# Arrival of gathered rows counted by half ring groups in a four-layer graph network kernel

## The diff under test

Each ring group has two semaphores for arrived rows in place of one, the first four gathers count on one and the last four on the other. The relay of SyncE and the scaling of ScalarE raise `arrived` once for each half. `need` in the step tables counts half groups (the chunk's number shifted by 2 and not by 3). TensorE reads the need of the fourth and of the eighth step of a group and waits for each ahead of that half's matmuls. The other readers of `need` are adapted: the semaphores that they wait on rise by two for a group.

```diff
-        gathered = [sem(f"rows_gathered{k}") for k in range(LAP)]
+        gathered = [[sem(f"rows_gathered{k}{h}") for h in range(2)] for k in range(LAP)]
...
                 def groups(i, ks):
                     for k in ks:
-                        sp.wait_ge(gathered[k], 16 * GROUP * ((l - 1) * groups_of[k] + i + 1))
-                        sp.sem_inc(arrived, 1)
+                        for h in range(2):
+                            sp.wait_ge(gathered[k][h], 16 * HALF * ((l - 1) * groups_of[k] + i + 1))
+                            sp.sem_inc(arrived, 1)
...
-                        sp.wait_ge(fields_out, 2 * (LAP * (i - 1) + k + 1))
+                        sp.wait_ge(fields_out, 4 * (LAP * (i - 1) + k + 1))
...
                 def scale(i, k):
-                    act.wait_ge(gathered[k], 16 * GROUP * ((l - 1) * groups_of[k] + i + 1))
-                    for j in range(GROUP * k, GROUP * (k + 1)):
-                        ins = nc.scalar.activation(ring[:, j, 0:D], ring[:, j, 0:D], ACT.Copy,
-                                                   scale=weight[:, ds(GROUP * LAP * i + j, 1)])
-                    ins.then_inc(arrived, 1)
+                    for h in range(2):
+                        act.wait_ge(gathered[k][h], 16 * HALF * ((l - 1) * groups_of[k] + i + 1))
+                        for j in range(GROUP * k + HALF * h, GROUP * k + HALF * (h + 1)):
+                            ins = nc.scalar.activation(ring[:, j, 0:D], ring[:, j, 0:D], ACT.Copy,
+                                                       scale=weight[:, ds(GROUP * LAP * i + j, 1)])
+                        ins.then_inc(arrived, 1)
...
-                            ).then_inc(gathered[k], 16)
+                            ).then_inc(gathered[k][j // HALF], 16)
...
-                step(nc.vector.tensor_scalar(step_int, step_chunk[k], 3, None, ALU.logical_shift_right))
-                step(nc.vector.tensor_scalar(step_need, step_int, 1.0, float(CHUNK_GROUPS), ALU.add, ALU.min))
+                step(nc.vector.tensor_scalar(step_int, step_chunk[k], 2, None, ALU.logical_shift_right))
+                step(nc.vector.tensor_scalar(step_need, step_int, 1.0, float(2 * CHUNK_GROUPS), ALU.add, ALU.min))
...
-                        need = pe.value_load(need_row[n][:, ds(GROUP * g + GROUP - 1, 1)], min_val=1,
-                                             max_val=CHUNK_GROUPS)
                         if l == 0:
+                            need = pe.value_load(need_row[n][:, ds(GROUP * g + GROUP - 1, 1)], min_val=1,
+                                                 max_val=2 * CHUNK_GROUPS)
                             pe.wait_ge(fields_out, 2 * need)
                         else:
-                            pe.wait_ge(arrived, (l - 1) * CHUNK_GROUPS + need)
+                            needs = [pe.value_load(need_row[n][:, ds(GROUP * g + HALF * (h + 1) - 1, 1)], min_val=1,
+                                                   max_val=2 * CHUNK_GROUPS) for h in range(2)]
                         for h in range(2):
                             pe.wait_ge(hots, groups_before(l) + g + 1)
                             if pairs:
                                 pe.wait_ge(added, adds_before(l) + HALF * g + 2 * (h + 1))
                             else:
                                 pe.wait_ge(added, adds_before(l) + GROUP * g + HALF * (h + 1))
+                            if l > 0:
+                                pe.wait_ge(arrived, (l - 1) * 2 * CHUNK_GROUPS + needs[h])
```

More of the change, by code:

```diff
@@ L670, in clear_slots @@
                 nc.scalar.copy(ring[:, GROUP * k:GROUP * (k + 1), D:D + FIELDS],
-                               record[:, ds(GROUP * (LAP * i + k), GROUP), :]).then_inc(slots_ready, 1)
+                               record[:, ds(GROUP * (LAP * i + k), GROUP), :]).then_inc(slots_ready, 2)
             def finish_rows(i, k):
@@ L707, in src_keys @@
             def src_keys(g):
-                need = act.value_load(need_row[1][:, ds(GROUP * g + GROUP - 1, 1)], min_val=1, max_val=CHUNK_GROUPS)
+                need = act.value_load(need_row[1][:, ds(GROUP * g + GROUP - 1, 1)], min_val=1, max_val=2 * CHUNK_GROUPS)
                 act.wait_ge(fields_out, 2 * need)
@@ L853, in copy_fields @@
                         nc.gpsimd.tensor_copy(to[:, ds(GROUP * (LAP * i + k), GROUP)],
-                                              ring[:, GROUP * k:GROUP * (k + 1), D + f]).then_inc(fields_out, 1)
+                                              ring[:, GROUP * k:GROUP * (k + 1), D + f]).then_inc(fields_out, 2)
             pool.wait_ge(psem("rows_added"), 1)
@@ L1130, in expand @@
                 dve.load(slots_r, slot_row[0][:, ds(GROUP * g, GROUP)])
-                need = dve.value_load(need_row[0][:, ds(GROUP * g + GROUP - 1, 1)], min_val=1, max_val=CHUNK_GROUPS)
+                need = dve.value_load(need_row[0][:, ds(GROUP * g + GROUP - 1, 1)], min_val=1, max_val=2 * CHUNK_GROUPS)
                 slots = [dve.snap(slot, min_val=0, max_val=LAP * GROUP - 1) for slot in slots_r]
```

## What the kernel has to compute

```python
# L0: one product and two weighted hops
support = x @ weight
h1 = spmm(edge_row, edge_col, edge_val, support)   # segment_sum(edge_val * dense[edge_col], edge_row)
h2 = spmm(edge_row, edge_col, edge_val, h1)
out = relu(hop_w[0] * h1 + hop_w[1] * h2 + residual)
# L1: three times
agg = segment_sum(h[src], dst) * inv_deg
h = h @ W_self[l] + agg @ W_neigh[l] + bias[l]     # relu but for the last
# L2
h = segment_sum(w[:, None] * x[col], row); h = leaky(h @ W + b)
# L3: 16 relations
msg = einsum('nf,rfo->rno', h, weight)[rel_type, src] * norm * gate
agg = relu(segment_sum(msg, dst))
```

## Where the time went without the edit

| | |
|---|---|
| time, median of 3 | 8934.04 us (8930.39 to 8934.43) |
| profiled execution | 8927.79 us, span 8926.0 us |
| TensorE matmuls busy | 5682.3 us (64%) |
| VectorE busy | 4558.4 us (51%) |
| ScalarE busy | 2185.1 us (24%) |
| GpSimd busy | 5354.5 us (60%) |
| gathers of passes 1 to 5 (L869, `table`) | 3920, 946 ns each |
| gathers of pass 6 (L869, `rel_table`) | 784, 945 ns each |
| matmuls of the steps (L1517) | 11936, two a step; 380 ns median, 792 ns longest |
| granted TensorE clock, mean | 0.828 of full speed |

### Profiler output for the unedited kernel

How to read it: one execution, slowest core, us unless ns; L and a number is a source line. 1 busy time by engine, 2 the same in 40 slices (tenths; PEclk the granted TensorE clock), 3 DMA queues, 4 the chain that set the end, 5 groups by cost and what they waited for, 6 DMA issues and landing times. The chain is left out here.

```text
span 8926.0 us, 120434 instructions
## 1 busy us (share of the span) xinstructions
PE 5682.3 (64%) x21363; PEld 4171.1 (47%) x21388; DVE 4558.4 (51%) x9105; ACT 2185.1 (24%) x5933; POOL 5354.5 (60%) x5953
## 2 busy tenths in 40 slices
PE   6665657856666555565555655552655599976565
PEld 4444436644554444454444544442444444444444
DVE  7656555666666445544455455445333333334444
ACT  2555544433334000020000200001000044433332
POOL 0577760057775677757777577774777600047776
PEclk9988889978888888888888888886777799987777
DMA  2222237643333333333333333333333333433333
GB/s 60 90 106 105 106 129 236 212 151 105 105 105 107 109 105 105 105 99 105 105 105 105 99 105 105 105 105 111 105 105 105 112 134 134 136 118 105 105 105 116
DMA packets 569594, 1019.45 MB, mean 114 GB/s; under 512 B 106357, under 2 KB 393772, under 8 KB 569508
## 3 DMA queue, kind: packets, MB, share of 16 engines
q0 software_dynamic: 263648, 723.34, 26.8%
q1 hardware_dynamic: 294676, 288.31, 9.9%
q10 hardware_dynamic: 11184, 6.83, 0.3%
HBM read 757.50 MB, written 260.58 MB: 114 GB/s over the span
## 5 line engine op out<-in xcount | busy, mean ns | idle before, releaser
L1517 PE MATMUL ps_sum<-ring,onehot 128*128 x11936 | 3749.2, 483 | 2699.5 <-SPq L437 1489.5
L1517 PEld LDWEIGHTS ps_sum<-ring,onehot 128*128 128x128 f32 x11936 | 2891.9, 249 | 3526.0 <-issue 2975.7
L869 POOL DMA_INDIRECT ring<-table,stage x3920 | 3707.0, 946 | 1261.8 <-issue 1151.3
L1213 DVE TENSOR_TENSOR acc<-acc,ps_sum 128x256 f32 x4208 | 1767.1, 420 | 2721.6 <-PE ps_sum L1517 2236.7
L841 POOL DMA_INDIRECT by_src<-ring,stage x784 | 760.8, 970 | 350.8 <-issue 237.8
L869 POOL DMA_INDIRECT ring<-rel_table,stage x784 | 740.8, 945 | 279.3 <-issue 231.7
L652 ACT COPY stage<-D_idx 128x8 int32 (+1 forms) x294 | 57.2, 197 | 2827.2 <-PE ps_sum L1517 2825.6
L1417 PE MATMUL ps_sum<-ring,nhT 128*128 128x512 f32 x1568 | 711.2, 597 | 0.6
L884 POOL COPY acc<-zeros 128x256 f32 (+1 forms) x245 | 103.3, 423 | 996.4 <-ACT nodes L763 706.6
L1464 PE MATMUL ps_sum<-acc,keep 128*128 x1664 | 498.9, 453 | 269.3 <-DVE keep L1126 268.5
L1116 DVE TENSOR_TENSOR onehot<-ps_M,D_key 128x1024 f32<-128x1024 f32 x520 | 631.5, 1215 | 7.3 <-issue 6.7
(11 more groups left out here) (186 smaller groups left out, 3550.1 us busy)
## 6 DMA issues: line engine op xcount, KB each, us to landing
ring<-by_src SPq DMA_DIRECT2D x98, 1056.0 KB, 5.2
rel_table<-onehot SPq DMA_DIRECT2D x392, 256.0 KB, 2.1
ring<-table,stage POOLq DMA_INDIRECT x3920
table<-nt SPq DMA_DIRECT2D x196, 128.0 KB, 1.7
by_src<-ring,stage POOLq DMA_INDIRECT x784, 2.4
ring<-rel_table,stage POOLq DMA_INDIRECT x784
acc<-in_x_dram SPq DMA_DIRECT2D x12, 896.0 KB
hD<-nodes SPq DMA_DIRECT2D x49, 128.0 KB, 1.7
```

Of the source, the lines that this page charges most:

```text
L869: nc.gpsimd.indirect_dma_start(out=ring[:, slot, 0:D], out_offset=None, in_=table, in_offset=bass.IndirectOffsetOnAxis(ap=stage[:, slot:sl ...
L1213: nc.vector.tensor_tensor(a, a, ps_sum[:, of:of + 1, :], ALU.add).then_inc(added, 1)
L1517: ins = nc.tensor.matmul(ps_sum[:, of:of + 1, :], onehot[:, GROUP * (k % 2) + j, :], ring[:, ds(slot, 1), 0:D], start=not (pairs and j % 2 ...
```

## Expected

GpSimd was taken to bound the six gather passes, so only their ends could gain: 8.8 us in four unweighted passes plus 8.6 us in two weighted ones, 17.4 us (0.19%), giving 8917 us, range 8907 to 8928.

## Measured

The kernel needs nearly the same time, 0.15% less.

The changed kernel takes 8920.43 us (median of 20 runs, 8916.65 to 8922.91) against 8933.77 us before (20 runs, 8930.39 to 8937.52). The ratio is 0.9985, with a 95% interval of 0.9978 to 0.9991: faster by 13.3 us. The profiled execution has a span of 8916.1 us against 8926.0.

What follows compares the result with a forecast made beforehand.

Steps and rivals of the forecast that it cites:

- within 0.2%: Whole kernel: the case that its time stays within 0.2% of the kernel before; chance 0.54.
- GpSimd sets the pace of the passes, so finer waits buy nothing inside them: Six gather passes: GpSimd issues a gather every 1.25 us whatever TensorE does; an earlier first half only fills TensorE's idle time.
- the 6.5 us reckoned with: Inside the passes: TensorE's matmuls for a group of eight take some 6.5 us against 10 us of gathers.
- Extra register loads of TensorE and relays of SyncE fit into slack: One more register load on TensorE per step group and one relay on SyncE per chunk group, both in slack.
- The ends of the passes lose one half of matmuls and adds, in the weighted passes half of the scaling as well: Pass ends: only the second half waits for the last arrival; 2.2 us go, in weighted passes also 1.65 us of scaling.
- The backlog of adds: Ends of the two weighted passes: a small backlog, perhaps 0.5 us each, goes.
- Unweighted passes were to gain 2.2 us each, weighted ones 4.3 us, 17.4 us in sum: Pass ends: four unweighted passes gain 8.8 us, two weighted ones 8.6 us; 17.4 us in sum, 0.19%.
- At a clock only a little lower nothing would change: TensorE in the passes: a clock only a little below full would leave the kernel's time as it is.
- a far slower kernel, at 10630 us: Strongest way to slower: TensorE's clock falls, 16 matmuls take 12.7 us against GpSimd's 10 us; slower had chance 0.04.
- The 1700 us: Time added at TensorE's lower clock level over six passes of some 105 groups, giving 10630 us in all.

## Looking back

### Why the prediction was right, and which step of it missed

The main cause of the measured gain is the end of each of the six gather passes: the time from the start of a pass's last gather to the end of its last add fell from 75.95 us to 63.22 us in sum over the six profiled ends, by 12.7 us, and the median time by 13.3 us. With the finer waits taken out of the last step group of each pass alone the kernel took 8935.1 us, against 8931.6 us for the kernel before beside it, no gain at all; with them in the last step group alone it took 8910.5 us. The prediction of 8917 us lay 3.4 us too low, within its range, and "within 0.2%" was its likeliest case and the measured one. That it came so near is in part luck: it left out the lower clock on both sides, 9.5 us in the changed kernel and 4.6 us in the kernel before, and the second made up for half of the first.

- **GpSimd sets the pace of the passes, so finer waits buy nothing inside them.** Right. The six stretches from first to last gather took 5875.4 us before and 5873.4 after, a gather every 1.25 us, while TensorE's waits for rows became twice as many. TensorE had 5.9 us of matmuls for each chunk group of 10 us (3466.9 us over 588 groups), a little less than the 6.5 us reckoned with.
- **Extra register loads of TensorE and relays of SyncE fit into slack.** Right in effect: the six stretches did not grow. No run measured the two costs by themselves.
- **The ends of the passes lose one half of matmuls and adds, in the weighted passes half of the scaling as well.** Right in mechanism. With ScalarE scaling whole groups again, the ends of the weighted passes 1 and 6 went from 11.3 and 12.1 us to 14.4 and 15.4 us, 3.1 and 3.3 us: more than the 1.65 us of scaling that it delays, since the arrival count in halves is also what TensorE's half waits live on. In pass 6 sixteen matmuls (5.40 us) then stood behind the scaling in place of eight (3.77 us). The backlog of adds, put at 0.5 us in each weighted pass, stood in one of them only: from the end of the scaling to TensorE's start it took 1.09 us in pass 6 before and 0.15 after, but in pass 1 0.14 before and 0.26 after.
- **Unweighted passes were to gain 2.2 us each, weighted ones 4.3 us, 17.4 us in sum.** Too much: passes 2 to 5 gained 1.04, 0.73, 1.29 and 2.50 us (5.6 and not 8.8), passes 1 and 6 3.74 and 3.43 us (7.2 and not 8.6). This is the step that was mis-sized. It priced the last eight matmuls at 1.99 us, as the kernel before showed them, where they directly followed other work. Once the first half no longer waits for the last arrival, TensorE has nothing to do for 3 to 4.6 us ahead of the last half, and the eight matmuls then took 3.77, 3.78, 3.51, 3.00, 3.62 and 3.77 us at a granted clock of 0.50 to 0.64 of full speed (1.2 GHz for all or most of them): 21.5 us in place of 11.9, a loss of 9.5 us. The kernel before already had a part of this loss, in passes 1 and 5, whose last sixteen matmuls took 6.34 and 6.25 us where 3.98 is the full clock, 4.6 us together. 17.4 + 4.6 - 9.5 = 12.5 us, against 12.7 measured. The sum is closer than its parts: by the same reckoning pass 1 gained 1.1 us less than it should and pass 6 0.9 us more.
- **At a clock only a little lower nothing would change.** Wrong at the ends. It holds inside a pass, where GpSimd is waited for, but the last half stands behind the last arrival with nothing beside it. With six matmuls of zeros added ahead of each last half, the halves took 1.89 to 1.99 us at a clock of 1.00, the ends of the passes fell by a further 9.3 us, and the kernel took 8908.1 us. The prediction had the lower clock only as a way to a far slower kernel, at 10630 us, with every group of sixteen matmuls at 792 ns each, 12.7 us against the 10 us of eight gathers. That did not occur, the passes kept 5873 us, and the price was too high: the matmuls overlap, and eight of them at a clock of 0.50 took 3.77 us, so sixteen would take some 7.5 us (an estimate from this row), still under 10. The 1700 us also set 10 us against each of 105 step groups, where a pass has only 98 chunk groups of gathers; by 12.7 us a step group it would have been some 2100 us.

The rows of TensorE's clock agree with the Trainium skill, "TensorE: Matmul & The Clock Gate", section "HAM oscillation — how this bites in real kernels": there short bursts of matmuls with waits for transfers between them start at the low clock each time. Here an idle time of 4.30 us ahead of eight matmuls went with 3.51 us for them, one of 1.78 us with 1.99 us. The same page of the Trainium skill says in the section "What's actually happening" that "the default state is throttled, and activity releases the throttle"; the added matmuls of zeros, which raised the clock of the last halves from 0.50 to 0.64 up to 1.00, agree.

What stays open: the 12.7 us come from one profiled execution of each kernel and the 13.3 us from medians, and between the two profiled executions the span fell by 9.9 us only, since the work ahead of, between and behind the passes took 4.8 us longer. Whether that is the change or the scatter of single executions no run settles. Open too is how much of the 6.1 us that whole-group scaling gives back at the ends is in the timed runs, which show 2 to 4 us.

### What to carry to other kernels

When one engine feeds the rest at a fixed pace, a finer arrival count cannot speed up the stretch; it pays once for each drain, that is each end of a pass for which the next stage waits, by the work that no longer stands behind the last arrival. Count the drains, price that work, and price what is left at the clock that TensorE will have after the longer wait: here that took back 9.5 us of a possible 22. If the finer wait is wanted only for the drain, put it only there, or keep TensorE at work until the last rows come; held each against its own runs of the kernel before, these gave 21.1 and 23.5 us where finer waits everywhere gave 13.3.

### What the runs showed of the hardware

- Waiting in smaller pieces changed where the low clock falls. The mean granted clock even rose a little, from 0.827 to 0.830 in 28 runs of the kernel before to 0.832 to 0.836 in 20 runs of the changed one, but the last halves of passes 2, 3 and 6 went from 1.00 to 0.50, 0.55 and 0.50.
- Matmuls of zeros into an unused accumulator kept or raised the granted clock. In pass 3 twelve records of them, 2.75 us, followed a half that took 1.99 us, and the next eight matmuls ran at 1.00 after 1.84 us of idle time; in pass 2 they took 3.92 us behind a half at 0.50 that took 3.77 us, and the next eight ran at 1.00.
- Rows are not there when GpSimd has issued their gather: in passes 2 to 5 TensorE's last half began 4.3 to 4.7 us after the start of the last gather, and in the kernel before its whole last group began 4.2 to 4.8 us after it (4.67 and 4.54 us in pass 3), where the gather itself takes 0.95 us. In this time TensorE goes idle.
